# Early layer norm of groups 4 to 15: three of four tiles normalised on GpSimd instead of ScalarE

## The chip, the cores and the metric

The kernel runs on one core of one Trainium2 chip. A core has five engines with a queue of their own each: TensorE (PE in the rows; PEld are its weight loads), VectorE (DVE), ScalarE (ACT), GpSimd (POOL) and SyncE (SP), which only issues transfers here. Sixteen DMA engines move the data. The metric is the device time of one execution in microseconds (us).

## What is computed

The input is 32 sequences of 256 tokens with 128 features. A first block normalises every token (layer norm without gain), feeds it through a recurrence with tanh over the 256 time steps, projects and normalises the states and adds them to the input. A second block is a mixture of eight experts of which each token uses two, again with a layer norm ahead and behind.

```python
def _layernorm(x, axis=-1, eps=1e-05):
    m = jnp.mean(x, axis=axis, keepdims=True)
    v = jnp.var(x, axis=axis, keepdims=True)
    return (x - m) / jnp.sqrt(v + eps)
...
        exp_decay = jnp.exp(-jnp.minimum(A, 10.0))
        Bx = jnp.einsum('bsi,ni->bsn', x, B_w)
        def step(state, bx_t):
            state = jnp.tanh(exp_decay * state + bx_t)
            return (state, state)
...
    x = L0_attn_x
    x = x + _layernorm(_L0_attn_ref(_layernorm(x, axis=-1), L0_attn_A, L0_attn_B_w, L0_attn_Wo, L0_attn_bo), axis=-1)
    x = x + _layernorm(_L0_ffn_ref(_layernorm(x, axis=-1), L0_ffn_gate_w, L0_ffn_wg, L0_ffn_wu, L0_ffn_wd), axis=-1)
    return x
```

The change touches the innermost call, the layer norm of the raw input ahead of the recurrence.

## The kernel before

**Tiling.** The 8192 tokens lie in 64 tiles of 128 tokens by 128 features in the SBUF tensor `X`. A tile holds 4 time steps of all 32 sequences. Four tiles are a group (`GT` is 4), so there are 16 groups, and a group holds 16 time steps.

**Rounds.** After a short start every engine runs through rounds c = 0 to 21 (`in_rounds`). Round c makes the 16 recurrence steps of group c, and beside them it does, for older groups, the output projection and its norm (c-1, c-2), the second layer norm (c-3, c-4), routing (c-4, c-5) and the scatter of rows to their experts (c-5). Rounds 2 to 7 also load, transpose and split the experts' weights, four weight blocks a round. From round 8 the expert tiles ("turns") start, four a round, and from turn 56 they run alone until turn 135.

**The step chain.** One recurrence step is two small instructions on two engines that wait for each other: VectorE's `drive = decay * hid + input` (line 1162, 128 x 32) and ScalarE's tanh (line 897, 128 x 32). VectorE's one reads two SBUF tensors, both in `hid`. Every other instruction of the two engines stands in program order between these, at a place written out by hand ("step s" of the round).

**The early layer norm.** Groups 0 to 3 (`AHEAD` is 4) are normalised ahead of the rounds. Group 4+m, for m = 0 to 11, is done in the rounds 0 to 3, one group for every four steps; m = 4c + s//4 is called a block, and its four steps are parts 0 to 3. The work on a group goes through four engines:

- VectorE: statistics of its four tiles in parts 0 and 1 of block m (line 1034), mean and variance in part 2 (lines 1039 and 1042).
- GpSimd: 1/sqrt as a power of -0.5 (line 519, 128 x 4), in `ln1` of its queue; the results lie in `rs1`.
- VectorE: the bias -mean*rs (line 1029) in part 1 of block m+1; it waits for the power.
- ScalarE: three tiles as `X*rs + bias` into `xh2` (line 855), in parts 2 and 3 of block m+1 and part 0 of block m+2. VectorE: the fourth tile (line 1049), in part 3 of block m+1.
- TensorE: four transposes (line 611, in `late_transposes`), and ScalarE's copy of their result to `H` (line 849) in part 1 of block m+3.

`xh2` is the same memory as `act_m` and has two buffers, so the tiles of a group wait until the group two before it is transposed (`ln1_t`). The semaphore `ln1_x` counts the three tiles, `ln1_x3` the fourth.

**GpSimd's other work.** In the rounds it also makes the powers for the later norms (line 549, in the middle of round c, with VectorE's line 1227 as its user in step 7) and issues the scatters (line 538), from round 5 on. In TensorE's queue, round c starts with the output projection (lines 761 and 764), which waits for the last step of round c-1; behind it stand the transposes for blocks 4c and 4c+1, then weights, the input product of the next group (line 620), and the transposes for blocks 4c+2 and 4c+3.

Of the kernel before, what the change touches and what calls it, by code (L numbers as in the profile page):

```python
# [25 lines left out]
ALU = mybir.AluOpType  # L26
# [3 lines left out]
P = 128  # L30
# [29 lines left out]
def build(nc, x, A, B_w, Wo, bo, gate_w, w_gate, w_up, w_down, out):  # L60
# [4 lines left out]
    GT = 4  # L65
# [44 lines left out]
    for b, n in enumerate(FINISH_AT):  # L110
        g = min(m for m in POWERS if b in POWERS[m])
# [8 lines left out]
    with ctx:  # L120
# [183 lines left out]
        def late(m):  # L304
            return 0 <= m < LATE
# [173 lines left out]
        def _(pool):  # L479
# [39 lines left out]
                pool.tensor_tensor(rs1[:, u, :], ve1[:, u, :], half[:, 0:GT], ALU.pow).then_inc(ln1_rs, 1)  # L519
            in_pairs(pool, 0, AHEAD, ln1)  # L520

            def in_round(c, u):
                def late_powers(blocks):
                    for j in blocks:
                        m, _ = stage(c, 4 * j)
                        if late(m):
                            ln1(AHEAD + m, m % 2)

                def scatter(parts_of):
                    if valid(c - 5):  # L530
                        g = c - 5
                        if parts_of[0] == 0:
                            pool.wait_ge(pos_ok, g + 1)
                            pool.wait_ge(rows_ok, g + 1)
                            pool.wait_ge(pr_ok, 2 * g + 2)
                        for j in parts_of:
                            k, w = j // 2, j % 2
                            pool.indirect_dma_start(  # L538
                                out=x_sorted, out_offset=bass.IndirectOffsetOnAxis(
                                    ap=pos[:, w, GT * g + k:GT * g + k + 1], axis=0),  # L540
                                in_=xr[:, g % 3, w, k, :], in_offset=None).then_inc(scat[g % 3], 16)

                late_powers([0])
                if valid(c - 2) or valid(c - 3):
                    a, b = (0 if valid(c - 2) else GT), (2 * GT if valid(c - 3) else GT)
                    pool.wait_ge(ve_ok, c - 1)
                    wait_for(pool, o_n, GT * min(c - 3, NG))
                    wait_for(pool, l2_x, GT * (c - 4))
                    pool.tensor_tensor(rs[:, 1 - u, a:b], ve[:, 1 - u, a:b], half[:, a:b], ALU.pow).then_inc(rs_ok, 1)  # L549
                late_powers([1, 2, 3])  # L550
                scatter(range(2 * GT))
# [294 lines left out]
        def _(act):  # L846
# [45 lines left out]
            def in_round(c, u):  # L892
                def step(s):

                    if valid(c):
                        act.wait_ge(u_ok, TPT * GT * c + s + 1)
                        act.activation(hid[:, u, at_step(s):at_step(s) + NB], drive[:, s % 2, :],  # L897
                                       ACT.Tanh).then_inc(h_ok, 1)
                    m, part = stage(c, s)
                    if part >= 2 and late(m - 1):  # L900
                        ln1_norm(AHEAD + m - 1, (m - 1) % 2, part - 2)
                    if part == 0 and late(m - 2):
                        ln1_norm(AHEAD + m - 2, m % 2, 2)
                    if part == 1 and late(m - 3):
                        ln1_copy(AHEAD + m - 3, (m - 3) % 2)
                    n = turn_of(c, s // 4)
                    if n is not None:
                        if n == 0 and part == 0:
                            xe_high(0)
                        if part == 1:  # L910
                            xe_high(n + 1)
                        elif part == 2:
                            silu(n)
                        elif part == 3:
                            hT_copy(n - 1)
# [604 lines left out]
```

## Time and profile before

| | us |
|---|---|
| median of 3 runs | 611.64 |
| lowest and highest | 610.45, 613.06 |
| the profiled execution | 614.35 |
| its span, first to last instruction | 612.5 |
| outside the span | 1.85 |

| engine | busy us | share of the span |
|---|---|---|
| TensorE matmul | 527.7 | 86% |
| VectorE | 387.3 | 63% |
| ScalarE | 351.9 | 57% |
| GpSimd | 328.5 | 54% |

A timeline row gives the start, the duration, the engine, the line of the kernel, the operation and what it writes and reads, with shapes; a bracket at its end tells how long the engine had been idle and who ended that. Durations of pipelined neighbours overlap, so that the time from one start to the next is what an instruction costs its queue. The shares are means over stages of different kinds: the first 118 us have no expert tile, and all that the change touches lies in the first 60.

### The profile page before, as it was taken

The numbers are of one execution on the slowest core, as the hardware profiler recorded it, in microseconds if no ns is written. First come the engines' busy times: TensorE is split into PE (matmuls) and PEld (weight loads), VectorE is DVE, ScalarE is ACT, GpSimd is POOL, SyncE is SP. The second block draws the span as 40 slices with busy tenths as digits, with TensorE's granted clock in tenths as the row PEclk, the third lists the DMA queues.
The fourth block names the chain that finished last, engine by engine and source line by source line (L and its number), as shares of the span: only waits on it lengthen the run. The fifth ranks groups of instructions, "written<-read, shape, count | busy, mean of one in ns | idle before, by whom it ended". The sixth has DMA issues, their size and how long they took to land.

```text
span 612.5 us, 15264 instructions
## 1 busy us (share of the span) xinstructions
PE 527.7 (86%) x3350; PEld 440.1 (72%) x3350; DVE 387.3 (63%) x1796; ACT 351.9 (57%) x1027; POOL 328.5 (54%) x342
## 2 busy tenths in 40 slices
PE   2567766688999999899999999979999999999970
PEld 1245655467777777777788888868888888888860
DVE  4698687866887777777656664424444567664723
ACT  3798776655676565655654344525455776565630
POOL 4243137744656545466556300787787777427753
PEclk9997787778999999999999999979999999999995
DMA  9526688781576517665622211443333324335323
GB/s 199 119 71 234 220 273 289 215 293 31 193 236 229 166 51 235 225 206 173 176 75 75 72 44 45 106 103 96 97 93 96 97 62 125 97 102 160 87 55 113
DMA packets 84038, 86.22 MB, mean 141 GB/s; under 512 B 10985, under 2 KB 58354, under 8 KB 83954
## 3 DMA queue, kind: packets, MB, share of 16 engines
q1 hardware_dynamic: 75762, 68.40, 37.7%
q0 software_dynamic: 8192, 16.86, 10.1%
q8 instruction: 34, 0.56, 0.4%
q14 instruction: 50, 0.41, 0.2%
HBM read 27.99 MB, written 57.22 MB: 139 GB/s over the span
## 4 chain that ended last, share of the span: by engine, by line
PE 69%; DVE 9%; ACT 6%; issue 5%; POOL 4%; DMA 3%; SPq 2%; DVEq 0%; ACTq 0%; POOLq 0%
PE ps L680 19%; PE ps L643 10%; PE ps L644 9%; PE ps L645 9%; PE ps L668 9%; PE ps L764 3%; PE ps L631 3%; POOL x_sorted L538 2%; DVE drive L1162 2%; PE ps L761 2%; PE ps L822 2%; PE ps L620 1%; PE ps L788 1%; DMA x_sorted<-xr,pos 1%; ACT xnT L953 1%
## 5 line engine op out<-in xcount | busy, mean ns | idle before, releaser
L538 POOL DMA_INDIRECT x_sorted<-xr,pos x128 | 125.6, 981 | 87.9 <-DVE pos L1219 53.5
L680 PE MATMUL ps<-Wd,hT 128*128 x1088 | 147.1, 278 | 6.5 <-DVE xeT_lo L1087 5.6
L1081 DVE TENSOR_TENSOR hid_m<-act_m,ps 128x512 f32<-128x512 f32 x136 | 93.5, 687 | 76.4 <-PE ps L645 51.6
L680 PEld LDWEIGHTS ps<-Wd,hT 128*128 128x128 f32 x1088 | 132.8, 192 | 9.7 <-issue 8.8
L643 PE MATMUL ps<-W,xeT_hi 128*128 x272 | 126.2, 464 | 5.7 <-issue 4.6
L878 ACT ACTIVATE act_m<-ps 128x512 f32<-128x512 f32 x136 | 81.3, 598 | 69.3 <-PE ps L645 67.5
L644 PE MATMUL ps<-W,xeT_hi 128*128 x272 | 108.3, 398 | 0.0
L645 PE MATMUL ps<-W,xeT_lo 128*128 x272 | 108.0, 397 | 0.0
L567 POOL DMA_INDIRECT H<-y_sorted,pos x64 | 60.9, 952 | 76.8 <-issue 71.8
L890 ACT COPY hT<-ps 128x512 f32<-128x512 f32 x136 | 79.7, 586 | 21.8 <-PE ps L668 20.5
L884 ACT CAST xeT_hi<-ps 128x128 fp32r<-128x128 f32 x136 | 35.9, 264 | 90.2 <-PE ps L631 88.7
L668 PE MATMUL ps<-ident,hid_m 128*128 128x128 f32 x544 | 82.4, 274 | 3.0 <-ACT xnT L953 3.0
L897 ACT ACTIVATE hid<-drive 128x32 f32<-128x32 f32 x256 | 59.2, 231 | 40.5 <-DVE drive L1162 38.4
L668 PEld LDWEIGHTS ps<-ident,hid_m 128*128 128x128 f32 x544 | 64.7, 141 | 20.9 <-issue 7.9
L1094 DVE TENSOR_SCALAR y_out<-ps,stage_in 128x128 f32<-128x128 f32 x136 | 47.5, 349 | 49.4 <-PE ps L680 48.1
L1162 DVE SCALAR_TENSOR_TENSOR drive<-hid,decay 128x32 f32<-128x32 f32 x255 | 62.7, 246 | 13.5 <-ACT hid L897 11.9
L643 PEld LDWEIGHTS ps<-W,xeT_hi 128*128 128x128 f32 x272 | 52.3, 192 | 16.8 <-issue 8.3
L1087 DVE TENSOR_TENSOR xeT_lo<-ps,xeT_hi 128x128 fp32r<-128x128 f32 x136 | 38.9, 286 | 39.7 <-ACT xeT_hi L884 39.5
L645 PEld LDWEIGHTS ps<-W,xeT_lo 128*128 128x128 f32 x272 | 52.0, 191 | 12.3
L644 PEld LDWEIGHTS ps<-W,xeT_hi 128*128 128x128 f32 x272 | 52.5, 193 | 3.6
L549 POOL TENSOR_TENSOR rs<-ve,half 128x8 f32<-128x8 f32 (+1 forms) x17 | 27.6, 1623 | 48.3 <-DVE ve L1283 48.3
L631 PE MATMUL ps<-ident,stage_in 128*128 128x128 f32 x136 | 37.8, 278 | 8.5 <-DMA stage_in<-x_sorted 8.5
(155 smaller groups left out, 750.3 us busy)
## 6 DMA issues: line engine op xcount, KB each, us to landing
y_sorted<-zero SPq DMA_DIRECT2D x66, 512.0 KB, 4.4
stage_in<-x_sorted SPq DMA_DIRECT2D x136, 64.5 KB
y_sorted<-y_out SPq DMA_DIRECT2D x136, 64.0 KB
X<-in_L_attn_x_dram SPq DMA_DIRECT2D x16, 256.0 KB, 7.3
out_dram<-H SPq DMA_DIRECT2D x32, 128.0 KB
stage_in<-in_L_ffn_wg_dram SPq DMA_DIRECT2D x8, 256.0 KB, 4.4
stage_in<-in_L_ffn_wu_dram SPq DMA_DIRECT2D x8, 256.0 KB, 3.5
stage_in<-in_L_ffn_wd_dram SPq DMA_DIRECT2D x8, 256.0 KB, 3.4
```

The source lines that it names most:

```text
L538: pool.indirect_dma_start(out=x_sorted, out_offset=bass.IndirectOffsetOnAxis(ap=pos[:, w, GT * g + k:GT * g + k + 1], axis=0), in_=xr[:, g ...
L567: pool.indirect_dma_start(out=to, out_offset=None, in_=y_sorted, in_offset=bass.IndirectOffsetOnAxis(ap=pos[:, w, GT * g + k:GT * g + k + ...
L643: pe.matmul(acc, xeT_hi[:, n % 2, :], hi, start=True, stop=False)
L644: pe.matmul(acc, xeT_hi[:, n % 2, :], lo, start=False, stop=False)
L645: pe.matmul(acc, xeT_lo[:, n % 2, :], hi, start=False, stop=True).then_inc(done, 1)
L668: last = pe.transpose(ps[:, TH, k * P:(k + 1) * P], hid_m[:, n % 2, k * P:(k + 1) * P], ident[:])
L680: last = pe.matmul(ps[:, XY, Y:Y + D], hT[:, n % 2, k * P:(k + 1) * P], Wd[:, bass.ds((listed[n] * IC + k) * D, D)], start=k == 0, stop=k ...
L878: act.activation(act_m[:, n % 2, :], ps[:, gate_bank(n), :], ACT.Silu).then_inc(silu_ok, 1)
L890: act.copy(hT[:, n % 2, :], ps[:, TH, :]).then_inc(hT_ok, 1)
L897: act.activation(hid[:, u, at_step(s):at_step(s) + NB], drive[:, s % 2, :], ACT.Tanh).then_inc(h_ok, 1)
L1081: dve.tensor_tensor(hid_m[:, n % 2, :], act_m[:, n % 2, :], ps[:, up_bank(n), :], ALU.mult).then_inc(hid_ok, 1)
L1162: dve.scalar_tensor_tensor(out=dst, in0=before, scalar=decay[:, 0:1], in1=hid[:, u, at_step(s):at_step(s) + NB], op0=ALU.mult, op1=ALU.add ...
```

## The change

For groups 4 to 15, ScalarE's three activations are removed. GpSimd does the three tiles instead, as `(x - mean) * rs` with one instruction each, straight behind the power of the same group. Groups 0 to 3, the fourth tile on VectorE and all semaphores and their counts stay as they are. VectorE still makes the bias, for its fourth tile.

```diff
+            def ln1_norms(g, u):
+                pool.wait_ge(ln1_rs, g + 1)
+                wait_for(pool, ln1_t, g - 1)
+                for k in range(3):
+                    pool.tensor_scalar(xh2[:, u, k * P:(k + 1) * P], X[:, GT * g + k, :], mv1[:, u, k, 0:1],
+                                       rs1[:, u, k:k + 1], ALU.subtract, ALU.mult).then_inc(ln1_x, 1)
+
             def in_round(c, u):
                 def late_powers(blocks):
                     for j in blocks:
                         m, _ = stage(c, 4 * j)
                         if late(m):
                             ln1(AHEAD + m, m % 2)
+                            ln1_norms(AHEAD + m, m % 2)
@@
                     m, part = stage(c, s)
-                    if part >= 2 and late(m - 1):
-                        ln1_norm(AHEAD + m - 1, (m - 1) % 2, part - 2)
-                    if part == 0 and late(m - 2):
-                        ln1_norm(AHEAD + m - 2, m % 2, 2)
                     if part == 1 and late(m - 3):
```

GpSimd's queue in rounds 0 to 6, before. L519 are the early powers, L549 those of the later norms, L538 the scatters:

```order
L519 TENSOR_TENSOR rs<-ve,half 128x4 x13
L549 TENSOR_TENSOR rs<-ve,half 128x4
L519 TENSOR_TENSOR rs<-ve,half 128x4 x3
L549 TENSOR_TENSOR rs<-ve,half 128x8 x3
L538 DMA x_sorted<-xr,pos 67584x129 x8
```

The same stretch in the changed kernel, from block 8 (the start of round 2); the new lines are L526, and old line 549 is now 557:

```order
L519 TENSOR_TENSOR rs<-ve,half 128x4
L526 TENSOR_SCALAR act_m<-X,mv,rs 128x128 x3
L557 TENSOR_TENSOR rs<-ve,half 128x4
L519 TENSOR_TENSOR rs<-ve,half 128x4
L526 TENSOR_SCALAR act_m<-X,mv,rs 128x128 x3
```

Three tiles stand behind each of the twelve powers, and in round 2 also ahead of the power of the later norms.

ScalarE's queue in steps 1 to 4 of round 2, before. L897 is the tanh, L849 the copy of transposed tiles, L927 the copy of a weight block:

```order
L849 COPY H<-ps 128x512
L897 ACTIVATE hid<-drive 128x32
L855 ACTIVATE act_m<-X,nmr,rs 128x128
L927 CAST W<-ps 128x4x128
L897 ACTIVATE hid<-drive 128x32
L855 ACTIVATE act_m<-X,nmr,rs 128x128
```

And in the changed kernel (old lines 849, 897 and 927 are now 857, 905 and 931):

```order
L857 COPY H<-ps 128x512
L905 ACTIVATE hid<-drive 128x32
L931 CAST W<-ps 128x4x128
L905 ACTIVATE hid<-drive 128x32
L931 CAST W<-ps 128x4x128
```

Between two tanhs only the weight copy is left; the tiles that stood ahead of it are gone.

## Rows read from the trace of the kernel before

**Rows 1.** Page: the chain that ended last, shares of the span by engine.
```profile
PE 69%; DVE 9%; ACT 6%; issue 5%; POOL 4%; DMA 3%; SPq 2%; DVEq 0%; ACTq 0%; POOLq 0%
```

**Rows 2.** Chain that ended last, in order of time: start, us, what.
```profile
86.84 0.14 DVE pos L1219
...
87.28 1.19 POOL x_sorted L538
...
110.41 7.36 DMA x_sorted<-xr,pos
...
121.51 0.46 PE ps L631
```

**Rows 3.** Windows, rounds 0 to 3: length, busy by engine, clock, DMA share, GB/s.
```profile
21.20:31.10 9.90, 4.80 (x11) 2.34 (x12) 9.28 (x61) 7.52 (x28) 4.00 (x4) 1.00 0.24 52
31.10:42.30 11.20, 7.76 (x38) 5.72 (x36) 10.32 (x69) 9.99 (x34) 4.01 (x5) 1.00 0.01 1
42.30:57.00 14.70, 8.54 (x48) 6.55 (x48) 13.38 (x78) 13.00 (x43) 5.06 (x6) 0.84 0.66 220
```

**Rows 4.** Timeline of ScalarE, three steps of round 0.
```profile
25.50 0.23 ACT L897 ACTIVATE hid<-drive 128x32 f32<-128x32 f32 x1
25.64 0.48 ACT L855 ACTIVATE act_m<-X,nmr,rs 128x128 f32<-128x128 f32 x1
26.05 0.23 ACT L897 ACTIVATE hid<-drive 128x32 f32<-128x32 f32 x1
```

**Rows 5.** Timeline of ScalarE, two places in round 2.
```profile
43.24 0.23 ACT L897 ACTIVATE hid<-drive 128x32 f32<-128x32 f32 x1
43.38 0.48 ACT L855 ACTIVATE act_m<-X,nmr,rs 128x128 f32<-128x128 f32 x1
43.76 0.56 ACT L927 CAST W<-ps 128x512 fp32r<-128x512 f32 x1
44.23 0.23 ACT L897 ACTIVATE hid<-drive 128x32 f32<-128x32 f32 x1
...
51.22 0.50 ACT L855 ACTIVATE act_m<-X,nmr,rs 128x128 f32<-128x128 f32 x1
51.60 0.46 ACT L946 ACTIVATE tmp<-ps,nmr,rs 128x128 f32<-128x128 f32 x1
```

**Rows 6.** Timeline of ScalarE, step 5 of rounds 1 and 3.
```profile
34.63 0.58 ACT L849 COPY H<-ps 128x512 f32<-128x512 f32 x1 [0.64 <-PE ps L611]
...
61.97 0.58 ACT L849 COPY H<-ps 128x512 f32<-128x512 f32 x1 [1.34 <-PE ps L611]
```

**Rows 7.** Groups by line and form: count, busy us, mean ns, idle before them.
```profile
L519 POOL TENSOR_TENSOR rs<-ve,half 128x4 f32<-128x4 f32 x16 | 16.2, 1013 | 34.8 <-DVE ve L1042 34.8
L575 POOL TENSOR_TENSOR H<-H,hid 128x512 f32<-128x512 f32 x8 | 10.4, 1294 | 0.1
L549 POOL TENSOR_TENSOR rs<-ve,half 128x8 f32<-128x8 f32 x15 | 25.5, 1703 | 47.6 <-DVE ve L1283 47.5
L491 POOL TENSOR_SCALAR_AFFINE_SELECT ident<-ident 128x128 f32<-128x128 f32 x1 | 0.3, 282 | 0.1
```

**Rows 8.** One line of VectorE: duration ns min/median/max, first and last start.
```profile
L1465 DVE SCALAR_TENSOR_TENSOR H<-H,fr,X x64: 317/347/1401, 498.1 to 608.3; 128x128 f32<-128x128 f32 x64
```

**Rows 9.** Timelines of GpSimd and VectorE where both work.
```profile
568.46 1.30 POOL L575 TENSOR_TENSOR H<-H,hid 128x512 f32<-128x512 f32 x1
568.51 1.67 DVE L1465 SCALAR_TENSOR_TENSOR H<-H,fr,X 128x128 f32<-128x128 f32 x2
...
23.03 1.01 POOL L519 TENSOR_TENSOR rs<-ve,half 128x4 f32<-128x4 f32 x1 [7.33 <-DVE ve L1042]
23.40 0.25 DVE L1162 SCALAR_TENSOR_TENSOR drive<-hid,decay 128x32 f32<-128x32 f32 x1 [0.29 <-ACT hid L897]
```

**Rows 10.** Timeline of VectorE, the bias in round 0 and in round 2.
```profile
24.52 0.15 DVE L1029 SCALAR_TENSOR_TENSOR nmr<-mv,rs 128x4 f32<-128x4 f32 x1
...
48.34 0.15 DVE L1227 SCALAR_TENSOR_TENSOR nmr<-mv,rs 128x4 f32<-128x4 f32 x1
```

## The prediction, made before the changed kernel was run

> **What bounds the kernel now.** I read the page first. TensorE carries 69% of the chain that ended last, VectorE, ScalarE and GpSimd 19% together [rows 1]. That mean hides two stages. Followed in order of time, the chain is not TensorE's before its transpose of the first expert tile at 121.51; ahead of it stand GpSimd's scatters from 87.28 on and the scatter's transfer of 7.36 us, and ahead of those VectorE's `pos` at 86.84, which comes at a fixed step of round 5 [rows 2]. Nothing in these rows waits for a fixed point in time. So a microsecond won or lost in the rounds 0 to 3 arrives nearly whole at the end, and what must be found is how these rounds change.
>
> Round by round: in round 0 VectorE is busy 9.28 of 9.90 us and ScalarE 7.52; in round 1, 10.32 and 9.99 of 11.20; in round 2, 13.38 and 13.00 of 14.70; GpSimd only 4.0 to 5.1 [rows 3]. The two engines of the step chain are both nearly full and GpSimd is not, which is what the change goes by. But ScalarE's work costs only where ScalarE is what a step waits for.
>
> **What the removal is worth.** A tile on ScalarE takes its queue 0.41 us (25.64 to 26.05). In round 0 it stands in the gap between two tanhs that are 0.55 apart (25.50 to 26.05) [rows 4]. A gap without any tile is 0.55 too, since VectorE's half of the step lies in it. So these tiles are hidden behind VectorE, and taking them away gives nothing: I count 0 for round 0. In round 1 the late steps are those with copies or VectorE work ahead of them, also 0.
>
> In round 2 the tile is not alone. From 43.24 to 44.23 a step takes 0.99, with the tile 0.38 of it and the weight copy behind it [rows 5]. Without the tile the next tanh comes 0.38 earlier and VectorE is ready for it. The step after is the same, 0.38. In steps 10 to 12 the tile stands ahead of the output norm: 51.22 to 51.60 is again 0.38 [rows 5]. Three times 0.38 would be 1.14; I count two thirds of it, 0.74, as in two of the three VectorE adds to `X` between its steps and becomes late next. Together 0.76 + 0.74 = **1.5 us won in round 2**. Two steps of round 3 have a tile and a weight copy as well, but behind them, at step 5, ScalarE waits 1.34 us for TensorE's transposes, and these stand behind the output projection and not behind ScalarE [rows 6]. What is won ahead of that wait only makes it longer: 0.
>
> **What the addition costs GpSimd.** The trace has no instruction of this kind. The nearest by shape is the select on 128 x 128, one input, 0.28 us; the nearest by arithmetic is the addition of 128 x 512, two inputs, 1.29 us [rows 7]. A quarter of the addition is 0.32. The upper bound takes a fixed part from the powers: 4 columns 1.01, 8 columns 1.70, so 0.17 a column and 0.33 fixed; (1.29 - 0.33) / 4 = 0.24, and 0.33 + 0.24 = 0.57. I take 0.35, near the select, since there is one input tensor; the ends 0.28 and 0.57 stay for the range. A group then takes GpSimd 1.01 + 3 * 0.35 = 2.06 us, and a block of four steps lasts 9.90 / 4 = 2.48 in round 0 and more later [rows 3]. So GpSimd keeps pace, and VectorE's bias at 24.52, 0.48 behind the end of the power at 24.04, finds it done as before [rows 9, 10]. What is queued behind its new wait for the transposes is the next power, and VectorE's bias behind that. Only block 4 waits, since its transposes stand behind the output projection and end about 34.6 [rows 6]; the power and three tiles of the next blocks catch up. The power of the later norms in round 2 comes 1.05 later, at 46.8, while its user stands at 48.34 [rows 10], so that costs nothing either. TensorE's transposes wait for GpSimd where they waited for ScalarE, and GpSimd is done earlier: 0.
>
> **What it costs VectorE.** This is the term that decides. Near the end, an instruction of VectorE with two SBUF inputs takes 0.35 us in the median and 1.40 at most [rows 8]. The 1.40 can be seen: two of them start at 568.51, just behind GpSimd's addition at 568.46, and take 1.67 together; the addition ends at 569.76, and the first ends with it [rows 9]. So such an instruction stands still while GpSimd streams a tensor. The step's own instruction (line 1162) is of that kind, and it is the chain. Against it: beside a power, from 23.03 to 24.04, line 1162 takes its usual 0.25 [rows 9]. A power computes long over four columns; a tile of 128 columns is like the addition and streams nearly all its time. I price it as the addition.
>
> The Trainium skill, SBUF — State Buffer, section "SBUF: two separate sides", says that the port pair that GpSimd and VectorE share is an exclusive lock, taken "for the whole instruction". By that rule a power too would stop line 1162, and the row beside the power shows that it doesn't; with the addition the trace agrees. By the rule as written a tile would hold the port for its full length, which is what I take; by the power's row it would cost nothing, and the time would be that of the first rival.
>
> The sum: three tiles are a window of 1.05 us. In rounds 0 and 1 two steps fall in it, each arriving at a random place in a tile of 0.35, so each waits 0.175: 0.35 a group. Other two-input work of VectorE (the bias, and perhaps the variance) comes right around it and shares the wait. VectorE has 0.6 us of idle time in all of round 0, so I give no slack. Of these eight groups one (block 3's tiles, in the first steps of round 1) lies ahead of the 0.64 us that ScalarE waits for TensorE at 34.63 [rows 6] and is swallowed: 7 * 0.35 = 2.45. In round 2 steps are 0.92 apart, about one in a window: 0.2 a group; the last group falls ahead of the wait of 1.34: 3 * 0.2 = 0.6. **Cost 3.05, gain 1.5, net +1.5 us.** The profiled execution of 614.35 becomes 615.9. It lay 2.7 above the median of the runs, 611.64; the same difference on the median gives 613.1, which is 0.25% more.
>
> **The rivals.**
> - *No conflict that counts.* A tile leaves the port free between its accesses as the power does, and the 1.5 of round 2 is all. For it: the row beside the power. Against: the addition. It gives 611.64 - 1.5 = 610.1.
> - *Starved or long tiles, the slower side.* The three tiles come back to back, and VectorE gets the port only behind the last of them; or a tile takes 0.57. Starved, the first step of a window waits about 0.77 of its 1.05 (it arrives 0.28 in, half a step): 7 * 0.77 + 3 * 0.6 = 7.2, less 1.5 is +5.7. At 0.57, windows of 1.7 with three steps that wait 0.28 each: 7 * 0.85 + 3 * 0.5 = 7.45, less 1.5 is +6; GpSimd's 1.01 + 1.71 = 2.7 a block is then over 2.48 too, but these waits lengthen the block to 3.3, so it is not the bound. Both give about 617.5. For it: the three have nothing between them but the queue. It is a clear slowdown from a wait of about 0.45 us a group on.
> - *The clock.* TensorE's granted clock is 1.00 in rounds 0 and 1 and 0.84 in round 2 [rows 3], a mix of its two levels, 2.4 and 1.2 GHz. If the shifted work moves the drop, the output projections, which two of ScalarE's waits stand behind [rows 6], come sooner or later: the same +1.5 with up to 2 either way, 611 to 615.
> - *It doesn't do what it says* can be left out: the queues show the tiles moved, all 36.
>
> The Trainium skill, GPSIMD Engine Reference, section 4.1, calls instructions with one input on GpSimd "roughly line-rate". At the 1.2 GHz of its section 1 that is an estimate of 0.11 us for 128 columns without the fixed part; no row here shows a rate like that. With a tile of some 0.25 the cost would be some 1.6 in place of 3.05 and the end near no change.
>
> **Chances.** Forecast 0.45, no conflict 0.20, starved or long 0.25, clock 0.10. The likeliest is 613.1. The range runs from 609.5 (no conflict, and a step or two more won) to 618.3 (starved, with the upper tile price partly on top). A measurement of this kernel can tell about 0.5% from no change, 3.06 us. Faster by more needs more than twice the gain that I can find: 0.05. Slower by more is nearly all of the third case (0.22), the worse part of the forecast's (0.07) and a little of the clock's (0.02): 0.31. The rest, 0.64, lies within.
>
> **What would show it.** In the changed profile: the tiles' mean (0.28 to 0.57; over 0.6 would make GpSimd the bound); line 1162's maximum and mean, 246 ns before, which rise to 0.4 or 0.5 us where a tile runs beside it if I am right and stay if the first rival is; round 0 longer by 1 to 1.5 us, round 2 shorter by about 1; VectorE's bias without a wait for GpSimd; the first expert tile's transpose at about 123. I am wrong in kind if VectorE's bias or TensorE's transposes wait for GpSimd, or if round 0 gets shorter.

## The result: slower by 5.4 us

Changed kernel: 617.77 us, the median of 4 runs (615.99 to 620.27), against 612.35 us for the kernel before on the same chip (610.45 to 613.36, 4 runs). The ratio is 1.0078, with a 95% interval of 1.0048 to 1.0108. The profiled execution of the changed kernel took 617.41 us with a span of 615.6; the one before took 614.35 with 612.5, so the two traces lie only 3.06 us apart while the medians lie 5.42 apart. The time is inside the range, but 4.7 above the forecast of 613.1. The loss is over the 3.06 us (0.5%) that the prediction held to be distinguishable; it gave such a loss a chance of 0.31, and 0.64 to a change that stays within.

The page of the changed kernel: first the busy time of the engines, then the chain that ended last (beside [rows 1]).

```profile
PE 532.9 (87%) x3350; PEld 443.8 (72%) x3350; DVE 387.7 (63%) x1796; ACT 339.7 (55%) x991; POOL 358.0 (58%) x378
...
PE 70%; DVE 8%; issue 6%; POOL 6%; ACT 5%; SPq 1%; DMA 1%; POOLq 0%; DVEq 0%; ACTq 0%
```

ScalarE lost 36 instructions (1027 to 991) and GpSimd gained 36 (342 to 378), as meant. GpSimd's share of the chain went from 4% to 6%; one per cent is 6 us, so that these rounded shares can't size the loss. The groups by line and form in the first 75 us show the new instruction, and VectorE's bias behind the power: count, then busy us, mean ns, and the idle time before it.

```profile
L526 POOL TENSOR_SCALAR act_m<-X,mv,rs 128x128 f32<-128x128 f32 x36 | 29.4, 826 | 1.3
...
L1033 DVE SCALAR_TENSOR_TENSOR nmr<-mv,rs 128x4 f32<-128x4 f32 x16 | 2.5, 158 | 5.8 <-POOL rs L519 5.8
```

A tile takes 0.83 us. The priced value was 0.35, the upper end 0.57. And the bias (line 1033), which had found its power done [rows 10], now waits 5.8 us in all for line 519. GpSimd's own timeline shows the pattern (start, us, what):

```profile
24.05 2.36 POOL L526 TENSOR_SCALAR act_m<-X,mv,rs 128x128 f32<-128x128 f32 x3
26.38 1.03 POOL L519 TENSOR_TENSOR rs<-ve,half 128x4 f32<-128x4 f32 x1
27.51 2.44 POOL L526 TENSOR_SCALAR act_m<-X,mv,rs 128x128 f32<-128x128 f32 x3
29.91 1.02 POOL L519 TENSOR_TENSOR rs<-ve,half 128x4 f32<-128x4 f32 x1
```

There is no idle time in it. From power to power is 29.91 - 26.38 = 3.53 us: 1.13 from the power's start to the first tile's, and three tiles at 0.80 from start to start. The forecast had 1.01 + 1.05 = 2.06, under the 2.48 of a block (2.37 in round 0, by the sharper marks below). So GpSimd has become the engine that sets the block. VectorE and ScalarE show it on their side:

```profile
27.44 0.16 DVE L1033 SCALAR_TENSOR_TENSOR nmr<-mv,rs 128x4 f32<-128x4 f32 x1 [0.39 <-POOL rs L519]
...
30.97 0.16 DVE L1033 SCALAR_TENSOR_TENSOR nmr<-mv,rs 128x4 f32<-128x4 f32 x1 [0.94 <-POOL rs L519]
```

```profile
29.67 0.23 ACT L905 ACTIVATE hid<-drive 128x32 f32<-128x32 f32 x1 [0.45 <-DVE drive L1166]
31.33 0.23 ACT L905 ACTIVATE hid<-drive 128x32 f32<-128x32 f32 x1 [0.96 <-DVE drive L1166]
```

The bias stands in VectorE's queue ahead of the next step (line 1166, which was line 1162). While it waits for the power at 30.93, the step stands behind it, and the tanh behind the step: 1.66 us between two tanhs, where the cheapest step takes 0.55. It happens once a block. Followed back in order of time, the chain is now GpSimd's alone from 22.93 to 55.67, in the middle of round 2; the piece of one block:

```profile
26.41 1.00 POOL rs L519
...
27.51 0.93 POOL act_m L526 x2
28.44 0.72 issue
29.16 0.79 POOL act_m L526
29.94 0.99 POOL rs L519
```

("issue" in the middle of three tiles is one whose record the chain leaves out; the timeline above has all three.) 

**How long the rounds are.** The windows of [rows 3] are cut at round numbers of time. Sharper is the first tanh of each round on ScalarE's timeline: any two kernels have it, and the difference of two is one round's length. In the kernel before, rounds 0 to 3 begin here:

```profile
21.37 0.23 ACT L897 ACTIVATE hid<-drive 128x32 f32<-128x32 f32 x1 [0.32 <-DVE drive L1157]
...
30.85 0.23 ACT L897 ACTIVATE hid<-drive 128x32 f32<-128x32 f32 x1
...
42.07 0.23 ACT L897 ACTIVATE hid<-drive 128x32 f32<-128x32 f32 x1
...
56.72 0.23 ACT L897 ACTIVATE hid<-drive 128x32 f32<-128x32 f32 x1 [0.19 <-DVE drive L1162]
```

and in the changed kernel here:

```profile
21.27 0.23 ACT L905 ACTIVATE hid<-drive 128x32 f32<-128x32 f32 x1 [0.32 <-DVE drive L1161]
...
32.59 0.23 ACT L905 ACTIVATE hid<-drive 128x32 f32<-128x32 f32 x1 [0.39 <-DVE drive L1166]
...
46.66 0.23 ACT L905 ACTIVATE hid<-drive 128x32 f32<-128x32 f32 x1 [0.39 <-DVE drive L1166]
...
63.30 0.23 ACT L905 ACTIVATE hid<-drive 128x32 f32<-128x32 f32 x1 [0.59 <-DVE drive L1166]
```

Rounds 0, 1 and 2 went from 9.48, 11.22 and 14.65 us to 11.32, 14.07 and 16.64: 6.68 more in all, 35.35 against 42.03. Round 1 is four blocks of 3.53, or 14.12. Round 3 is the same, 12.98 and 13.00. The first expert tile's transpose starts at 127.0, where it started at 121.5: 5.5 us later, where the forecast had about 123. The windows of these rounds (length, then busy us of PE, PEld, DVE, ACT, POOL, then the granted clock) answer [rows 3]:

```profile
21.27:32.59 11.32, 4.37 (x11) 2.00 (x12) 9.37 (x59) 4.61 (x18) 9.34 (x11) 1.00 0.19 41
32.59:46.66 14.07, 10.28 (x36) 7.08 (x35) 10.99 (x69) 5.94 (x21) 13.65 (x17) 1.00 0.01 2
46.66:63.30 16.64, 11.15 (x50) 8.55 (x49) 13.49 (x78) 8.86 (x30) 16.22 (x20) 0.89 0.61 205
```

GpSimd is busy 13.65 of 14.07 and 16.22 of 16.64; ScalarE, which had been nearly full, is at half. In round 2 the power of the later norms is late too: its bias (line 1231) waits where it waited for nothing before.

```profile
55.67 0.16 DVE L1231 SCALAR_TENSOR_TENSOR nmr<-mv,rs 128x4 f32<-128x4 f32 x1 [1.32 <-POOL rs L557]
```

That is the trace. Two theories fit a slowdown in these rounds. **Pace**: GpSimd's queue is longer than a block, and everything is the wait above. **Port**: VectorE's steps are held up while GpSimd streams, as the forecast had it. And the gain on ScalarE, 1.5 us by the forecast, may or may not be there.

### The profile page after: what moved, and what is told of

It is laid out like the page before. It is cut to its first block, busy times and chain, and to the rows that moved or that the text cites. A ratio compares the mean times of both kernels' runs of the same rounds, so it can differ in the third digit from the quotient of the medians.

```text
span 615.6 us, 15264 instructions
## 1 busy us (share of the span) xinstructions
PE 532.9 (87%) x3350; PEld 443.8 (72%) x3350; DVE 387.7 (63%) x1796; ACT 339.7 (55%) x991; POOL 358.0 (58%) x378
## 4 chain that ended last, share of the span: by engine, by line
PE 70%; DVE 8%; issue 6%; POOL 6%; ACT 5%; SPq 1%; DMA 1%; POOLq 0%; DVEq 0%; ACTq 0%
PE ps L688 19%; PE ps L651 10%; PE ps L653 9%; PE ps L652 9%; PE ps L676 9%; PE ps L772 3%; POOL act_m L526 3%; PE ps L639 2%; PE ps L769 2%; PE ps L796 2%; PE ps L830 2%; POOL rs L519 1%; ACT xnT L957 1%; PE ps L628 1%; DVE drive L1166 1%
```

## The experiments

The medians below stand beside runs of the kernel before on the same chip. In these sets a single run of the kernel before lies anywhere between 608.3 and 616.1 us, so that a median of some ten runs carries about 0.3% either way; the 5.4 above, of four runs on each side, is no firmer. The lengths of the rounds are much steadier (see e8), and I read most from them.

**One and two tiles on GpSimd (e1, e2).** Groups 4 to 15 have tile 0 alone, or tiles 0 and 1, on GpSimd; ScalarE keeps the others in their old places, with a semaphore of their own for GpSimd's.

```diff
+        ON_POOL = {4: (0,), 5: (0,), ..., 15: (0,)}      # e2: (0, 1)
...
-                for k in range(3):
+                for k in pool_tiles(g):
                     pool.tensor_scalar(xh2[:, u, k * P:(k + 1) * P], X[:, GT * g + k, :], mv1[:, u, k, 0:1],
-                                       rs1[:, u, k:k + 1], ALU.subtract, ALU.mult).then_inc(ln1_x, 1)
+                                       rs1[:, u, k:k + 1], ALU.subtract, ALU.mult).then_inc(ln1_p, 1)
```

> Groups 4 to 15: one of the three tiles on GpSimd, two left on ScalarE (a semaphore of its own for GpSimd's tiles). Pace theory (GpSimd's tile takes 0.8 us, a block costs its queue 1.12 + 0.81 per tile, and the step chain waits where that exceeds VectorE's own 2.37 us): 1.93 a block, no wait of VectorE's bias for the power, time within -0.6 to +0.5 us of the kernel before. Port theory (VectorE's two-input instructions stand still beside each tile, so the cost goes with the number of tiles): a third of +5.4, so about +1.8 us, and line 1162's counterpart grows beside each tile.

> The same with two tiles on GpSimd and one on ScalarE. Pace theory: 1.12 + 1.62 = 2.74 a block against 2.37 in round 0, and against 2.8 in round 1, where GpSimd is then not late: +0.5 to +1 us in round 0, nothing after it, less a part of the gain of round 2: -0.5 to +1 us in all. Port theory: two thirds of +5.4, +3.6 us.

e1: 613.93 against 611.57 us, ratio 1.0045 (1.0015 to 1.0075). e2: 613.84, 1.0032 (0.9992 to 1.0072). e1's groups (20 to 70 us) and its step instruction in the rounds 0 to 2 (duration ns min/median/max):

```profile
L538 POOL TENSOR_SCALAR act_m<-X,mv,rs 128x128 f32<-128x128 f32 x12 | 9.9, 829 | 4.9 <-PE ps L631 3.8
```

```profile
L1184 DVE SCALAR_TENSOR_TENSOR drive<-hid,decay x48: 219/244/255, 21.8 to 57.0; 128x32 f32<-128x32 f32 x48
```

The tile alone takes as long as among three, 829 ns. With one, no step instruction is longer than 255 ns although each tile covers one or two steps, and rounds 0 and 1 last 9.49 and 11.21 us: the kernel before to 0.01. So the port term, which had 0.175 for each step in a tile, is not there with one tile a block; with more it is small (see e7). With two tiles (1.01 + 1.6 + 0.12 = 2.7 a block) the rounds are 9.83, 11.54 and 15.25, and the bias begins to wait:

```profile
DVE nmr L1051 <- POOL rs L530: 0.5, 2, 0.3
```

The loss grows 0.01, 0.35, 1.84 in round 0 with one, two and three tiles: nothing until the queue is longer than a block, then more with each tile. In round 0 the queue starts with slack; in round 1 the 14.07 of the changed kernel is its four blocks of 3.53. That is Pace. What this does not explain is e1's median, 2.4 us up: 0.34 of it lies in round 2 and 0.5 in round 3 of its one trace (round 3 swings by as much in the kernel before, 12.98 and 13.63 in its two traces), and round 5 has another 1.4, to which e11 comes back.

**The tiles left out (e3).** ScalarE's activations are gone and GpSimd writes one column of each tile, so that the signals stay; the values of these tiles are left out of the computation.

```diff
-                    pool.tensor_scalar(xh2[:, u, k * P:(k + 1) * P], X[:, GT * g + k, :], mv1[:, u, k, 0:1],
-                                       rs1[:, u, k:k + 1], ALU.subtract, ALU.mult).then_inc(ln1_x, 1)
+                    pool.memset(xh2[:, u, k * P:k * P + 1], 0.0).then_inc(ln1_p, 1)
```

> The three tiles of groups 4 to 15 are made by nobody: ScalarE's activations are gone and GpSimd writes one column each (0.1 us) so that the counts stay. The output is then not the reference's. It measures what ScalarE's relief is worth alone. The prediction's term: -1.5 us, all of it in round 2. Rival: ScalarE is hidden there too, 0. Second rival: the waits that its tiles set for TensorE's transposes count as well, -3 us or more.

613.11 against 611.57 us, 1.0017 (0.9985 to 1.0048). The rounds are 9.47, 11.21 and 13.51: relieving ScalarE is worth nothing in rounds 0 and 1 and 1.14 us in round 2, where the forecast had 0, 0 and 1.5. But the median shows none of it. In this trace the lead of 1.16 us is lost in one round: rounds 3 and 4 last 12.97 and 12.59 us, as in the trace before (12.98 and 12.59), and round 5 lasts 13.61, where it had 11.87. One trace can't say whether that is chance; e8 and e11 take it up.

**What makes a tile long (e4).** The same instruction with constants in place of the two pointers, so that x is copied, not normalised.

```diff
-                    pool.tensor_scalar(xh2[:, u, k * P:(k + 1) * P], X[:, GT * g + k, :], mv1[:, u, k, 0:1],
-                                       rs1[:, u, k:k + 1], ALU.subtract, ALU.mult).then_inc(ln1_x, 1)
+                    pool.tensor_scalar(xh2[:, u, k * P:(k + 1) * P], X[:, GT * g + k, :], 0.0,
+                                       1.0, ALU.subtract, ALU.mult).then_inc(ln1_x, 1)
```

> The changed kernel with two constants (subtract 0, multiply by 1) in place of the two per-partition scalars, so the input is not normalised in groups 4 to 15. If reading the per-partition scalars makes the tile slow, it now takes 0.25 to 0.4 us; then the pace theory says 1.12 + 3 * 0.35 = 2.2 a block and a time of -1.5 to 0 us against the kernel before, and the port theory still some +2 to +3. If the tile stays at 0.8, the kernel stays at +5.

613.46 against 611.57 us, 1.0051 (1.0024 to 1.0078).

```profile
L526 POOL TENSOR_SCALAR act_m<-X 128x128 f32<-128x128 f32 x36 | 22.5, 648 | 1.5 <-PE ps L619 0.5
```

A tile takes 0.65 us (0.62 from start to start), still above the upper end of the forecast. A block is 2.95, and rounds 0 and 1 are 10.40 and 12.07, between before and changed. Four blocks would be 11.80, and round 1 is a little over that: Pace again, with tiles of another length.

**Only where ScalarE is late (e5).** The relief is worth something in round 2 alone, so only groups 11 and 13 move tiles, five in all.

```diff
+        ON_POOL = {11: (0, 1), 13: (0, 1, 2)}
```

> Only the five tiles that stood where ScalarE was late in round 2 go to GpSimd: two of group 11 and all three of group 13; the other 31 stay on ScalarE. GpSimd's blocks with tiles are 1.12 + 1.62 and 1.12 + 2.43 us against blocks of some 3.5 us in round 2. Pace theory: rounds 0 and 1 keep their 9.48 and 11.22 us, round 2 falls from 14.65 towards the 13.51 that it has with all tiles left out, so the step chain is 0.8 to 1.1 us early at round 3. At the end -1.1 us if that arrives whole; 0 if what follows gives it back, as the run with the tiles left out suggests, whose chain was early at round 5 and whose median was not. Port theory: nearly no cost from five tiles either, so this run does not tell it apart.

612.94 against 612.71 us, 1.0007 (0.9985 to 1.0029): no gain. Rounds 0 and 1 are as before (9.49, 11.21), round 2 is 14.53, 0.12 shorter. ScalarE's copy of H stands behind TensorE's transposes here:

```profile
47.08 0.58 ACT L869 COPY H<-ps 128x512 f32<-128x512 f32 x1 [1.33 <-PE ps L631]
```

The granted clock was 0.50 in that part of round 2, all of it the lower level (1.2 GHz), and the output projection took 2.08 us where it took 1.16 in the trace before. The second trace of the kernel before (e8) has the same 2.08 there and a round 2 of 14.68, so that at this clock the five tiles win 0.15. The 1.14 of e3 (and e11) came with a projection of 1.16. That the clock ate the rest fits this and the wait of 1.33, but it rests on one trace; no run has five tiles moved at the upper level, or all of them left out at the lower.

**The next power ahead of the tiles (e6).** GpSimd does the tiles of a group one block later, behind the next power, and as `X * rs + nmr` behind VectorE's bias.

```diff
-                    pool.tensor_scalar(xh2[:, u, k * P:(k + 1) * P], X[:, GT * g + k, :], mv1[:, u, k, 0:1],
-                                       rs1[:, u, k:k + 1], ALU.subtract, ALU.mult).then_inc(ln1_x, 1)
+                    pool.tensor_scalar(xh2[:, u, k * P:(k + 1) * P], X[:, GT * g + k, :], rs1[:, u, k:k + 1],
+                                       nmr1[:, u, k:k + 1], ALU.mult, ALU.add).then_inc(ln1_x, 1)
...
-                            ln1_norms(AHEAD + m, m % 2)
+                        if late(m - 1):
+                            ln1_norms(AHEAD + m - 1, (m - 1) % 2)
```

> The changed kernel with GpSimd's order turned round: the power of a group first, then the three tiles of the group before it (as X * rs + bias). Order theory (the cost is that a power stands behind three tiles): the bias finds its power, rounds 0 and 1 go back to about 9.5 and 11.2 us. Pace theory (GpSimd's sum of 3.5 us a block against 2.4 and 2.8): the queue is as long whatever its order, and rounds 0 and 1 stay near 11.3 and 14.1 us, time +4 to +6 us; only the waits change their names.

612.96 against 612.71 us, 1.0005 (0.9976 to 1.0035). I had expected the order to matter with tiles of 0.80, and changed the arithmetic with it. The arithmetic was the surprise:

```profile
29.01 1.31 POOL L526 TENSOR_SCALAR act_m<-X,rs,nmr 128x128 f32<-128x128 f32 x3
```

Three tiles in 1.31 us, 0.44 each, against 2.44. The run changed two things at once; what the order does is read against e9, which has the same two operations in the old order. e6's rounds are 9.65, 12.00 and 15.57 (e9's are 9.67, 11.30 and 13.72). VectorE's bias never waits, but the tiles come a block later, and TensorE's transposes and ScalarE's copy wait for them:

```profile
48.87 0.58 ACT L858 COPY H<-ps 128x512 f32<-128x512 f32 x1 [2.02 <-PE ps L620]
```

So with fast tiles this order is the worse one, by 2.5 us over the three rounds, of which the lower clock in round 2 (the projection took 2.08 us, in e9 1.16) may have a part. And the 1.9 us that e6 loses there against the kernel before don't show in its median: the ends follow these rounds only to some 2 us. e9, e10 and e12 take the arithmetic apart.

**A two-input addition beside the steps (e7).** The kernel before, with one addition of 128 x 256 on GpSimd behind each of the twelve powers; nothing uses its output.

```diff
+                            pool.tensor_tensor(junk[:], zero[:, 0:2 * D], zero[:, 2 * D:4 * D], ALU.add
+                                               ).then_inc(junk_ok, 1)
```

> The kernel before with one addition of 128 x 256 of constants on GpSimd behind each of the twelve early powers, its result unused. It asks what a two-input instruction on GpSimd, as in the last stage, does to VectorE's step. GpSimd's block is 1.1 + 0.7, within 2.37. Port theory for additions: the first two-input instruction of VectorE in it stands still for some 0.3 us, so round 0 is 1 to 1.5 us longer than 9.48. If VectorE's and GpSimd's accesses interleave: 9.5.

A single run: 615.16 us (before 612.71). GpSimd keeps pace here (1.02 + 0.77 = 1.8 a block), and still the rounds are 9.93, 11.79 and 15.64: 0.45, 0.57 and 0.99 more. In round 0 it is the bias, a two-input instruction too, that stands beside the addition and takes 0.29 in place of 0.15, three times. From round 1 on the step's own instruction is caught. GpSimd's and VectorE's timelines, in that order:

```profile
31.84 0.72 POOL L530 TENSOR_TENSOR junk<-zero 128x256 f32<-128x256 f32 x1
```

```profile
24.79 0.29 DVE L1033 SCALAR_TENSOR_TENSOR nmr<-mv,rs 128x4 f32<-128x4 f32 x1
...
31.86 0.76 DVE L1166 SCALAR_TENSOR_TENSOR drive<-hid,decay 128x32 f32<-128x32 f32 x1
```

The step's instruction starts 0.02 behind the addition and ends with it, 0.76 instead of 0.25. So the conflict of [rows 9] is real for an addition with two input tensors, in the rounds too. What fails is the step from there to a tile with one input: in the changed kernel the longest step instruction in all is 366 ns, the median as before. The one that starts at 29.27, 0.11 behind the start of the block's last tile, is one of these:

```profile
L1166 DVE SCALAR_TENSOR_TENSOR drive<-hid,decay x255: 209/247/366, 21.5 to 272.5; 128x32 f32<-128x32 f32 x128
...
29.27 0.37 DVE L1166 SCALAR_TENSOR_TENSOR drive<-hid,decay 128x32 f32<-128x32 f32 x1
```

The trace has six such steps in the rounds 0 to 2, of 294 to 366 ns. Each starts 0.11 to 0.19 us behind the start of a tile that follows another tile, and all six together are 0.55 us too long. The steps that fall elsewhere in a tile keep their length. So there is a short conflict, and it is a fraction of what was forecast.

The Trainium skill, SBUF — State Buffer, section "SBUF: two separate sides", has the shared port pair as an exclusive lock that one of the two engines holds for its whole instruction. The addition of e7 agrees with it (0.76 beside 0.72); the tiles of 0.83 do not (255 ns at most beside e1's twelve, 366 at most in the changed kernel).

**The kernel before once more (e8).** No edit.

> The kernel before, once more, for a second trace of it. Both theories: rounds 0 and 1 at 9.48 and 11.22 us to a few hundredths, since nothing in them hangs on the clock; rounds 4 to 8, in which TensorE's granted clock was 0.70 to 0.79, may differ by a microsecond or two each, and if they do, differences of that size in them are no effect of a change.

609.61 us, against 614.35 in the trace that the prediction read. Rounds 0, 1 and 2 are 9.49, 11.21 and 14.68: as before to 0.01, 0.01 and 0.03. The windows of these three rounds, first of the trace before, then of e8:

```profile
21.37:56.72 35.35, 20.65 (x94) 14.16 (x95) 32.63 (x204) 30.24 (x100) 13.06 (x13) 0.94 0.33 105
```

```profile
21.25:56.63 35.38, 22.39 (x94) 16.39 (x94) 32.65 (x204) 30.19 (x100) 13.06 (x13) 0.67 0.34 109
```

The granted clock was 0.94 in one and 0.67 in the other, and the rounds of this kernel did not care. Behind them they do: rounds 3 to 8 differ by 0.09 to 2.4 us each, and the last tanh comes 247.41 us behind the first in one trace and 243.72 in the other, of the same kernel. Rounds 0 to 2 are therefore a gauge of 0.03 us; the end of a single trace is one of some 4 us.

**Multiply, then add (e9); add, then multiply (e10).** The changed kernel in its own order, with another arithmetic for GpSimd's tiles, so that they do not hold the layer norm's values. e9 computes `X * rs + mean`, e10 `(X + mean) * rs`.

```diff
-                    ... mv1[:, u, k, 0:1], rs1[:, u, k:k + 1], ALU.subtract, ALU.mult)      # changed kernel
+                    ... rs1[:, u, k:k + 1], mv1[:, u, k, 0:1], ALU.mult, ALU.add)           # e9
+                    ... mv1[:, u, k, 0:1], rs1[:, u, k:k + 1], ALU.add, ALU.mult)           # e10
```

> The changed kernel, its order kept, with the tile as X * rs + mean in place of (X - mean) * rs: the same two per-partition scalars, other operations (the mean then has the wrong sign in three of four tiles, no work is left out). In the run with the power first the tiles were X * rs + bias and took 0.44 us in place of 0.80, so that run does not tell order from pace. Pace theory: the tile takes 0.44 here too, a block 1.12 + 1.33 = 2.45 us against 2.37; rounds 0 and 1 take 9.6 to 9.9 and 11.2 to 11.5 us (11.32 and 14.07 in the changed kernel), time within 1 us of the kernel before. Order theory (the power behind three tiles costs, whatever they take): rounds 0 and 1 keep most of the excess, 11 and 13.5 us.

> The same with (X + mean) * rs, so that only the first operation differs from the changed kernel. It asks whether the subtraction or the order of the two operations makes the tile slow. If the subtraction: 0.44 us a tile and rounds 0 and 1 as with X * rs + mean. If addition ahead of a multiplication is the slow form: 0.80 and 11.3 and 14.1 us.

e9: 611.17 against 611.40 us, 0.9993 (0.9962 to 1.0023). e10, a single run: 612.12. Their groups:

```profile
L526 POOL TENSOR_SCALAR act_m<-X,rs,mv 128x128 f32<-128x128 f32 x36 | 16.9, 481 | 2.3 <-PE ps L619 1.1
```

```profile
L526 POOL TENSOR_SCALAR act_m<-X,mv,rs 128x128 f32<-128x128 f32 x36 | 16.8, 478 | 2.3 <-PE ps L619 1.1
```

e10 differs from the changed kernel in one word, add for subtract, and its tile takes 478 ns in place of 826. Pointers, shape, order and waits are the same. It is the subtraction that costs, as the first of the two operations; no run has it as the second. The rounds of e10 are 9.65, 11.31 and 13.74, of e9 9.67, 11.30 and 13.72.

**The tiles left out, again (e11).** The kernel of e3.

> The kernel with the three tiles left out, again with more rounds, as its first median (613.1 against 611.6) lay above the kernel before although its step chain was 1.3 us early at round 3. Theory that the gain arrives: ratio 0.998, -1.2 us. Theory that it is given back in the rounds 4 to 8 or lost against TensorE's clock: ratio 1.000 or above.

613.21 against 611.40 us, 1.0022 (0.9994 to 1.0050). The rounds 0 to 2 are 9.47, 11.20 and 13.50 again, 1.2 us won, and again the median is not below the kernel before. And again round 5 is long: 13.29 us, against 11.87 and 11.78 in the two traces of the kernel before. The traces show where. TensorE centres four weight tiles with eight products (`centre`, `stage_in`) in the middle of the round; before, and in e11:

```profile
85.81 1.37 PE L747 MATMUL ps<-centre,stage_in 128*128 128x128 f32 x8
```

```profile
83.22 2.07 PE L766 MATMUL ps<-centre,stage_in 128*128 128x128 f32 x8
```

The windows of the steps 0 to 5 of that round, before and in e11, have a granted clock of 0.58 and of 0.50, the lower level (1.2 GHz) throughout:

```profile
82.29:86.33 4.04, 3.87 (x22) 3.07 (x21) 3.88 (x23) 3.33 (x14) 1.64 (x1) 0.58 0.85 295
```

```profile
79.23:83.71 4.48, 4.48 (x22) 3.42 (x22) 4.18 (x24) 3.34 (x13) 1.64 (x1) 0.50 0.71 236
```

Over the eight products themselves the mean clock was 0.81 before, so they ran at the upper level in part, and 0.50 in e11. Until step 5 the rounds run alike; by step 6 e11 is 0.44 us behind, by step 10 1.4, and it stays so to the end of the round. ScalarE stands behind TensorE here, and its copy of the next projection, one of the waits in this stretch, is longer. Before, and in e11:

```profile
88.51 0.58 ACT L871 COPY hid<-ps 128x512 f32<-128x512 f32 x1 [0.24 <-PE ps L620]
```

```profile
86.85 0.58 ACT L892 COPY hid<-ps 128x512 f32<-128x512 f32 x1 [0.81 <-PE ps L639]
```

The eight products take 1.37 and 1.16 us in the two of the kernel before and 1.19 in e4, with rounds 5 of 11.87, 11.78 and 11.73 us; in the changed kernel and the other ten experiments they take 2.05 to 2.07, and round 5 lasts 13.1 to 13.6. So the altered kernels, all but one, lose about 1.4 us there, a little more than the 1.2 us that the relief of ScalarE had won. What I can't show is that the alteration brings it: each experiment has one trace, the kernel before two, and round 4 (10.6 to 12.6 us) and round 8 (18.8 to 22.7) swing by more, the kernel before among them.

**The same computation without the subtraction (e12).** VectorE writes the negated mean ahead of the power, in place of the bias behind it; GpSimd's tiles and VectorE's fourth are `(X + (-mean)) * rs`. This computes the whole layer norm again.

```diff
-                    pool.tensor_scalar(xh2[:, u, k * P:(k + 1) * P], X[:, GT * g + k, :], mv1[:, u, k, 0:1],
-                                       rs1[:, u, k:k + 1], ALU.subtract, ALU.mult).then_inc(ln1_x, 1)
+                    pool.tensor_scalar(xh2[:, u, k * P:(k + 1) * P], X[:, GT * g + k, :], nmr1[:, u, k:k + 1],
+                                       rs1[:, u, k:k + 1], ALU.add, ALU.mult).then_inc(ln1_x, 1)
...
+                    dve.tensor_scalar(nmr1[:, u, :], mv1[:, u, :, 0], -1.0, None, ALU.mult).then_inc(ln1_nm, 1)
```

> A kernel that computes what the reference asks, with the fast form of the tile: VectorE writes -mean next to the variance in place of its bias (the same number of instructions), and GpSimd's three tiles and VectorE's fourth are (X + (-mean)) * rs. Pace theory: tiles of 0.44 us, a block of 2.45 us, rounds 0, 1 and 2 near 9.6, 11.3 and 13.7 us as with the wrong sign; no wait of VectorE for a power. The step chain is 0.7 us early at round 3. At the end -0.7 us if that arrives, 0 if it does not: ratio 0.998 to 1.001 against the kernel before, and some 5 us below the changed kernel. Rival, the subtraction only looked slow because of something else in that run: tiles at 0.8 and +5 us.

613.07 against 612.34 us, 1.0009 (0.9978 to 1.0039). Its groups, GpSimd's tile and VectorE's negation:

```profile
L527 POOL TENSOR_SCALAR act_m<-X,nmr,rs 128x128 f32<-128x128 f32 x36 | 16.6, 470 | 2.4 <-PE ps L620 1.2
...
L1051 DVE TENSOR_SCALAR nmr<-mv 128x4 f32<-128x4 f32 x12 | 2.3, 196 | 0.0
```

The rounds are 9.97, 11.69 and 13.85, a little longer than e9's and than expected. VectorE waits for no power, but it is itself busy 9.35 and 10.97 us in rounds 0 and 1, where e9 has 9.05 and 10.54: about what the rounds have grown. Together they last 35.51, 0.16 over the kernel before. The loss of the change is gone. It is no better than the kernel before, and none of the experiments has a median clear of noise below it.

## Why the prediction went as it did, point by point

The three rounds in one table (us from first tanh to first tanh; a tile and a block from start to start on GpSimd):

| kernel | tile | GpSimd per block | round 0 | round 1 | round 2 | sum |
|---|---|---|---|---|---|---|
| before | none | 1.0 | 9.48 | 11.22 | 14.65 | 35.35 |
| e3, left out | (one column) | | 9.47 | 11.21 | 13.51 | 34.19 |
| e9, mult and add | 0.44 | 2.43 | 9.67 | 11.30 | 13.72 | 34.69 |
| e4, constants | 0.62 | 2.95 | 10.40 | 12.07 | 14.93 | 37.40 |
| changed | 0.80 | 3.53 | 11.32 | 14.07 | 16.64 | 42.03 |

- **The stage and the sign: right; the time lies in the range by luck.** The rounds 0 to 2 decide, and the change is a loss. But the mechanism that the forecast gave for the loss is not the one that was measured: a cost of 3.05 that is nearly absent stood in for one of some 7.8 (6.68, and the 1.14 won) that was counted as nothing, and only the upper end of the range, set by the rival "starved or long tiles", takes the time in. Round 2 was to be about 1 us shorter and is 1.99 longer.
- **The gain: right in place, a little large.** 0 in rounds 0 and 1, and 1.14 in round 2 (e3) for 1.5, measured with TensorE at its upper level in the projection; at the lower, e5's five tiles won 0.15. In round 3 TensorE's transposes swallow the rest, as said: the copy of [rows 6] that waited 1.34 waits 1.46 in the changed kernel. That this gain is not in the medians (e3, e11) goes against the statement that what is won in these rounds arrives nearly whole.
- **The price of a tile, 0.35 with ends 0.28 and 0.57: the step that failed.** It measures 0.80. The two nearest rows [rows 7] were a select and an addition, and from them the price was worked out by columns and inputs. The arithmetic in the instruction was left out of account, and it decides: 0.44 with an addition, which the ends hold, and 0.80 with a subtraction. The Trainium skill, GPSIMD Engine Reference, section 4.1, calls one-input instructions "roughly line-rate", from which the prediction estimated 0.11 us without a fixed part. The tiles here took 0.44 to 0.80 us, fixed part included, against 0.34 for VectorE's tile, so the subtraction at least doesn't go by it.
- **"GpSimd keeps pace": false, by that price.** 3.53 a block against 2.37 in round 0 and 2.8 in round 1. By the prediction's own sum three tiles of 0.49 fill its block of 2.48. What was queued behind the tiles had been named rightly, the next power and VectorE's bias behind it; so had the signs, since a tile over 0.6 was said to make GpSimd the bound and a waiting bias to mean the wrong kind. Both came.
- **The port, +3.05: nearly nothing.** 0.01 us in two rounds with one tile in each block (e1), and six steps with 0.55 us together in the changed kernel, where GpSimd sets the block anyway. With three fast tiles the rounds 0 to 2 are 0.50 longer than without any (e9 against e3), and that holds what a block of 2.43 on GpSimd costs too. The addition from which it was priced does stop VectorE (e7); a tile with one input tensor holds a step's instruction 0.13 us at most in any trace, and stands much nearer to the power of [rows 9].
- **The later norms' power, 0: its bias waited 1.32** in round 2. Its slack of 1.5 was worked out for tiles of 0.35.
- **The rival "starved or long tiles", 617.5.** Nearest in number, and half right in its words: the tiles were long. But it took waits for the port that stretch the block, said that GpSimd is not the bound, and had a tile of 0.57. By the queue alone, rounds 0 and 1 at that length would have lost no more than with e4's tiles of 0.62, 1.8 us, and not 7.
- **The clock.** In the kernel before, the rounds 0 to 2 are indifferent to it (e8); in the changed kernel, whose projection in round 2 took 2.08 us, no second trace tells. It moves what comes behind them, and the profiled execution of before was a long one: the changed kernel is 6.68 us late at the end of round 2, 4.07 at the last tanh (251.48 behind the first, against 247.41), and 3.06 at the end of the pair. The other traces, this kernel's apart, have 243.7 to 248.1 us to the last tanh. So that return of 3.6 us is no effect of the change that I could show; the medians keep 5.4 of the 6.7.

What stays open: whether the 1.2 us won in round 2 are lost in round 5 in every execution or only in those traced. The place is known, TensorE at its lower clock while it centres the weights. Whether e1's 2.4 us lie there too is open with it. For the changed kernel, 6.7 us in rounds 0 to 2 and 1.3 in round 5 (13.17 for 11.87) are more than the median of 5.4, so the other rounds give something back; which ones, a single trace of each kernel can't tell.

## What to carry to other kernels

Before work is moved to an engine with spare time, write down what its queue then holds per block, and compare that with the block's own length: up to it the move cost nothing here unless the two engines held each other up (e7), beyond it the block becomes as long as the queue, through whoever waits for the next item in it. From e4 to the changed kernel four blocks of GpSimd's queue grew by 2.32 us and round 1 by 2.00. Price an instruction by its whole form, the arithmetic included, and where no row has that form, measure it alone first, since a factor of two sat in one word here. And when runs of one kernel differ by more than the effect, look for two marks in the trace between which they agree, as the first tanhs of the rounds did to 0.03 us.

## What the runs showed of the hardware

- GpSimd's `tensor_scalar` on 128 x 128 float32, from start to start: 0.80 us with subtract and multiply by two pointers, 0.62 with the same by constants, 0.44 with add and multiply in either order by pointers. VectorE takes 0.34 with multiply and add by pointers.
- A two-input addition on GpSimd holds VectorE's two-input instruction until it ends (0.72 beside 0.76). A one-input tile of 0.83 leaves it at 255 ns or less where it stands alone; among three it rises to 366 where it starts 0.11 to 0.19 us behind the start of a following tile.
- TensorE's eight products of 128 x 128 x 128 in float32 take 1.16 us where the clock has risen and 2.07 where it has not, and one kernel's traces have both levels in the same stretch.
- The same kernel ran 35.35 and 35.38 us through rounds 0 to 2 at a mean granted clock of 0.94 and 0.67. The same is not shown for a kernel whose ScalarE is relieved.
